# Per-row attention scaling with a ones column, and the second attention ahead of the mixing matrix

## What was changed

- The attention's product is turned round: the numerators, 128 rows at a time, are the stationary operand, and y is the moving one, 258 columns wide. One of its two added columns is ones, so that each row's sum of numerators comes out beside the row's output. e_sum and all that belongs to it goes.
- ScalarE takes the logarithm of that sum, the exponential of its negative, and scales the 128 x 256 block with it, per row, four times for an attention; the blocks alternate between the two banks of ps_a. TensorE turns each block back into one bank (ps_turn), and VectorE adds it to the input with max(out, -bias) + (x + bias), for which ScalarE adds the bias to x beforehand.
- On TensorE, the second attention's first three blocks go ahead of the turns of the mixing matrix. The values go to ps_c, and the similarity matrices are made in four pieces among the projections.
- The lengths come from products with accumulation, the inverse norms are spread by two transposes in place of diag_l and a matmul with ones, and VectorE has a new order of its parts.
- Layers 0 and 1 use one `norm` buffer, layers 2 and 3 another.

```diff
-        norm = sb("norm", [P, CT, N])
+        norms = [sb(f"norm{n}", [P, CT, N]) for n in range(2)]
+        norm_of = [norms[1], norms[1], norms[0], norms[0]]
...
-        y = [split(f"y{a}", [P, NT, C]) for a in range(2)]
+        y = [split(f"y{a}", [P, NT, YC]) for a in range(2)]
...
-        ps_y = [ps_a, ps_c]
+        ps_y = [(ps_a, ps_c), (ps_c, ps_a)]
         ps_keys = [ps_7, ps_6]
-        ps_top = [ps_6[:, 0:P], ps_7[:, C:C + P]]
-        ps_sums = ps_6
-        ps_o = [ps_c, ps_a]
+        ps_top = [ps_6[:, 0:P], ps_c[:, 1, 0:P]]
+        ps_acc = ps_a
+        ps_pv = ps_c
+        ps_turn = ps_6[:, :].rearrange("p (o m) -> p o m", o=CT)
...
+            def attend(a, e, m):
+                if m == 0:
+                    pe.wait_ge(y_lo[a], e + 1)
+                    pe.wait_ge(e_lo_01[a], e + 1)
+                    pe.wait_ge(e_lo_23[a], e + 1)
+                    if a == 0 and later(e - 1):
+                        pe.wait_ge(y_lo[1], e - 1)
+                    if a == 0 and first(e):
+                        pe.wait_ge(setup_lo, 6)
+                if a == 1 and m < 2 and exists(e + 2):
+                    pe.wait_ge(o_scaled[0], 4 * e + 11 + m)
+                if m >= 2:
+                    pe.wait_ge(o_scaled[a], 4 * e + m - 1)
+                acc = ps_acc[:, m % 2, :]
+                for n in range(NT):
+                    rows = [v[:, n, m * P:(m + 1) * P] for v in e_hl[a]]
+                    nc.tensor.matmul(acc[:, 0:YC], rows[0], y[a][0][:, n, :], start=(n == 0), stop=False,
+                                     skip_group_check=True)
+                    nc.tensor.matmul(acc[:, 0:C], rows[0], y[a][1][:, n, 0:C], start=False, stop=False,
+                                     skip_group_check=True)
+                    last = nc.tensor.matmul(acc[:, 0:YC], rows[1], y[a][0][:, n, :], start=False,
+                                            stop=(n == NT - 1), skip_group_check=True)
+                last.then_inc(acc_done[a], 1)
+            def turn_out(a, e, m):
+                if a == 0 and m == 0 and later(e - 1):
                     pe.wait_ge(row_clamped[1], e - 1)
...
+                if a == 1 and m == 0 and exists(e + 2):
+                    pe.wait_ge(x1_done, e + 3)
+                elif a == 1 and m == 0:
+                    pe.wait_ge(row_clamped[1], e + 1)
+                if m == 2:
+                    pe.wait_ge((x1_half, x4_half)[a], e + 1)
+                pe.wait_ge(o_scaled[a], 4 * e + m + 1)
+                for o in range(CT):
+                    last = nc.tensor.transpose(ps_turn[:, o, (m % 2) * P:(m % 2 + 1) * P],
+                                               o_rows[:, m, o * P:(o + 1) * P], ident[:, :])
+                last.then_inc(o_turned[a], 1)
...
+                    values(0, 0, b - 1)
+                if exists(b - 2):
                     spread_query(1, b - 2)
                 if exists(b - 1):
...
+                    values(0, 1, b - 1)
                     spread_norms(b - 1)
...
+                if exists(b):
+                    attend(0, b, 0)
+                    attend(0, b, 1)
+                    turn_out(0, b, 0)
+                    attend(0, b, 2)
+                    turn_out(0, b, 1)
+                    attend(0, b, 3)
                 if first(b):
                     weight_product(7, 1)
                 if exists(b - 1):
...
+                    values(1, 0, b - 1)
+                    values(1, 1, b - 1)
+                if exists(b):
+                    turn_out(0, b, 2)
+                    turn_out(0, b, 3)
+                if exists(b - 2):
+                    attend(1, b - 2, 0)
+                    attend(1, b - 2, 1)
+                    turn_out(1, b - 2, 0)
+                    attend(1, b - 2, 2)
+                    turn_out(1, b - 2, 1)
+                if exists(b - 1):
                     turn_mixing(b - 1)
...
+                if exists(b - 2):
+                    attend(1, b - 2, 3)
+                    turn_out(1, b - 2, 2)
+                    turn_out(1, b - 2, 3)
+                if exists(b - 1):
+                    mix(((0, 0), (0, 1)), b - 1)
...
+            def scale_out(a, e, m):
+                act.wait_ge(acc_done[a], 4 * e + m + 1)
+                if m == 0 and a == 0 and later(e - 2):
+                    act.wait_ge(o_turned[1], 4 * (e - 2))
+                elif m == 0 and a == 0 and later(e):
+                    act.wait_ge(o_turned[0], 4 * e)
+                if m == 0 and a == 1 and exists(e + 2):
+                    act.wait_ge(o_turned[0], 4 * (e + 3))
+                elif m == 0 and a == 1:
+                    act.wait_ge(o_turned[1], 4 * e)
+                acc = ps_acc[:, m % 2, :]
+                nc.scalar.activation(den_log[:, a, m:m + 1], acc[:, C:C + 1], ACT.Ln).then_inc(den_logged[a], 1)
+                act.wait_ge(den_logged[a], 4 * e + m + 1)
+                nc.scalar.activation(den_inv[:, a, m:m + 1], den_log[:, a, m:m + 1], ACT.Exp,
+                                     scale=-1.0).then_inc(den_inverted[a], 1)
+                act.wait_ge(den_inverted[a], 4 * e + m + 1)
+                nc.scalar.activation(o_rows[:, m, :], acc[:, 0:C], ACT.Copy,
+                                     scale=den_inv[:, a, m:m + 1]).then_inc(o_scaled[a], 1)
+            def add_bias(a, e, x_in):
+                act.wait_ge(norm_done[(0, 3)[a]], e + 1)
+                if a == 0 and first(e):
+                    act.wait_ge(setup_load, SMALL_LOADS * 16)
                 for o in range(CT):
...
+                    last = nc.scalar.activation(x_in[:, o, :], x_in[:, o, :], ACT.Identity, bias=bm_col[:, a, o:o + 1])
+                last.then_inc(x_biased[a], 1)
...
+            def lang_lengths(e):
+                dve.wait_ge(gram_done[0], e + 1)
+                if later(e):
+                    dve.wait_ge(norm_clamped, e)
+                for t in range(CT):
+                    last = nc.vector.scalar_tensor_tensor(diag_l[:, t, :], gram_l[:, t, t * P:(t + 1) * P], 1.0,
+                                                          ident[:, :], ALU.mult, ALU.mult, accum_out=norm2[:, t:t + 1])
+                last.then_inc(norms2, 1)
+                dve.wait_ge(norms2, e + 1)
+                if later(e):
+                    dve.wait_ge(norm_inv, e)
+                nc.vector.tensor_scalar_max(norm2_min, norm2, NORM_EPS * NORM_EPS).then_inc(norm_clamped, 1)
+            def grav_lengths(e):
+                dve.wait_ge(gram_done[1], e + 1)
                 if later(e):
                     dve.wait_ge(sq_added, e)
...
                     dve.wait_ge(grav_arg, e)
...
+                for t in range(CT):
+                    last = nc.vector.scalar_tensor_tensor(diag_g[:, t, :], gram_g[:, t, t * P:(t + 1) * P], 0.5,
+                                                          ident[:, :], ALU.mult, ALU.mult, accum_out=half_sq[:, t:t + 1])
+                last.then_inc(diags, 1)
...
+            def add_out(a, e, half, x_in, x_out):
+                columns = slice(half * C, (half + 1) * C)
+                dve.wait_ge(o_turned[a], 4 * e + 2 * half + 2)
+                if half == 0:
+                    dve.wait_ge(x_biased[a], e + 1)
+                if a == 1 and half == 0 and later(e):
                     dve.wait_ge(stored, 16 * e)
...
+                for o in range(CT):
+                    last = nc.vector.scalar_tensor_tensor(x_out[:, o, columns], ps_turn[:, o, :], bm_neg[:, a, o:o + 1],
+                                                          x_in[:, o, columns], ALU.max, ALU.add)
+                last.then_inc(((x1_half, x1_done), (x4_half, x4_done))[a][half], 1)
...
+                if exists(b):
+                    for n in range(NT):
+                        numerators(n, 0, b)
                 if exists(b - 2):
                     h_low(3, b - 2)
                 if exists(b - 1):
-                    gram_diagonals(b - 1)
-                if exists(b):
-                    numerators(0, 0, b)
-                    numerators(1, 0, b)
-                if exists(b - 1):
-                    inverse_norms(b - 1)
-                if exists(b - 2):
-                    queries(1, b - 2)
-                    largest_query(1, b - 2)
-                    shift_queries(1, b - 2)
-                    y_low(1, b - 2)
-                if exists(b):
-                    numerators(2, 0, b)
-                    numerators(3, 0, b)
-                if exists(b):
+                    lang_lengths(b - 1)
+                    grav_lengths(b - 1)
+                if first(b):
                     e_low(0, b)
-                if first(b):
                     weight_low(4)
                     weight_low(5)
                     weight_low(6)
-                if exists(b - 1):
+                if exists(b - 2):
+                    queries(1, b - 2)
+                    y_low_01(1, b - 2)
+                if exists(b) and not first(b):
+                    e_low(0, b)
```

(90 more changed lines are left out.)

341 lines of the change are left out of this document (112 added, 229 removed).

## The program it belongs to

```python
def _L0_gnn_ref(x, wq, wk, wm, bm):          # _L3_gnn_ref is the same
    q = jnp.einsum('c,bcn->bn', wq, x)
    k = jnp.einsum('c,bcn->bn', wk, x)
    scores = q[:, None, :] + k[:, :, None]
    scores = jnp.where(scores > 0, scores, NEG_SLOPE * scores)
    att = jax.nn.softmax(scores, axis=-1)
    agg = jnp.einsum('bcn,bmn->bcm', x, att)
    out = jnp.einsum('oc,bcm->bom', wm, agg) + bm[None, :, None]
    return jax.nn.relu(out)
...
h = jnp.maximum(_layernorm(x, axis=-1), 0.0)
x = x + _L0_gnn_ref(h, L0_gnn_wq, L0_gnn_wk, adj, L0_gnn_bm)
h = jnp.maximum(_layernorm(x, axis=-1), 0.0)
x = x + _L1_gnn_ref(h, adj, ...)             # two similarity matrices z z^T, mixed into K; K @ v @ W_O^T
h = jnp.maximum(_layernorm(x, axis=-1), 0.0)
x = x + _L2_gnn_ref(h, adj, adj, L2_gnn_bias)  # (adj * adj)^T @ h + bias
h = jnp.maximum(_layernorm(x, axis=-1), 0.0)
x = x + _L3_gnn_ref(h, L3_gnn_wq, L3_gnn_wk, adj, L3_gnn_bm)
```

## Where the time went without the edit

| what | before |
|---|---|
| time, median of 3 (lowest to highest) | 2046.67 us (2046.33 to 2047.23) |
| profiled execution: time, span | 2046.53 us, 2044.7 us |
| TensorE busy | 1754.0 us (86%) |
| VectorE busy | 1614.3 us (79%) |
| ScalarE busy | 793.4 us (39%) |
| GpSimd busy | 832.3 us (41%) |
| granted TensorE clock, mean | 0.938 |
| e_sum additions on GpSimd (L1229, L1235, L1237), x192 | 286.7 us |
| e_sum_lo on GpSimd (L1242), x64 | 93.2 us |
| o_buf + x_b on GpSimd (L1261), x32 | 76.5 us |
| diag_l scalings on VectorE (L1015), x64 | 48.0 us, 789 ns each |
| e_lo of one block on VectorE (L846), x32 | 22.9 us, 714 ns each |
| rec scaling of the outputs on VectorE (L1078), x64 | 78.0 us |
| o_buf relu on ScalarE (L746), x128 | 85.4 us |

### One profiled run, no edit

The page is one execution under the profiler, slowest core; times in us unless marked ns, Lnnn a source line. Parts: engine busy times, 40 slices in busy tenths (PEclk is TensorE's granted clock), DMA queues, the critical chain, the costliest instruction groups (busy, mean ns, idle before and its releaser), DMA issues.

```text
span 2044.7 us, 28561 instructions
## 1 busy us (share of the span) xinstructions
PE 1754.0 (86%) x10324; PEld 1524.8 (75%) x10324; DVE 1614.3 (79%) x2780; ACT 793.4 (39%) x1389; POOL 832.3 (41%) x710
## 2 busy tenths in 40 slices
PE   6798888888888898888898888898888898888885
PEld 4677777777777777777787777787777787777773
DVE  5588888887888887888887888877888877888863
ACT  3333344443344443344443344443334443434432
POOL 1233444443444443444443444443444443443433
PEclk9999999999999999999999999999999999999997
DMA  3000000000000000000000000000000000000000
GB/s 103 11 11 21 22 21 12 10 21 21 21 21 10 11 21 21 21 21 6 14 21 21 21 21 2 19 21 21 21 21 0 21 21 21 21 21 1 21 11 21
DMA packets 21939, 38.74 MB, mean 19 GB/s; under 512 B 3089, under 2 KB 3345, under 8 KB 21905
## 3 DMA queue, kind: packets, MB, share of 16 engines
q1 hardware_dynamic: 21904, 38.29, 5.3%
HBM read 21.50 MB, written 16.78 MB: 19 GB/s over the span
## 4 chain that ended last, share of the span: by engine, by line
issue 49%; POOL 29%; DVE 14%; PE 5%; ACT 2%; POOLq 1%; DMA 0%; SPq 0%; DVEq 0%; ACTq 0%
POOL e_sum L1237 5%; POOL e_sum_lo L1242 4%; POOL e_sum L1235 4%; POOL o_buf L1261 4%; POOL rstd L1255 3%; POOL var_eps L1250 2%; POOL x_b L1293 2%; DVE norm L928 2%; POOL e_sum L1229 2%; DVE y_lo L846 2%; DVE q_rel L961 2%; POOL lengths L1270 2%; DVE e_full L974 1%; DVE diag_l L1015 1%; DVE stats L897 1%
## 5 line engine op out<-in xcount | busy, mean ns | idle before, releaser
L1250 POOL TENSOR_TENSOR var_eps<-mean_var,eps_col 128x2 f32<-128x2 f32 x128 | 51.8, 405 | 381.5 <-DVE mean_var L904 378.3
L928 DVE TENSOR_SCALAR norm<-x_a,mean_var,rstd 128x512 f32<-128x512 f32 x128 | 121.9, 993 | 61.8 <-POOL rstd L1255 61.8
L1261 POOL TENSOR_TENSOR o_buf<-o_buf,x_b 128x1024 f32<-128x1024 f32 x32 | 76.5, 2390 | 217.0 <-ACT o_buf L746 217.0
L974 DVE TENSOR_SCALAR e_full<-w_row,exp_s,exp_q 128x512 f32<-128x512 f32 x256 | 161.0, 653 | 3.9 <-ACT w_row L695 3.3
L1220 POOL TENSOR_TENSOR e_lo<-e_full,e_hi 128x512 fp32r<-128x512 f32 (+1 forms) x64 | 117.7, 1839 | 109.8 <-ACT e_hi L704 109.8
L1242 POOL TENSOR_TENSOR e_sum_lo<-e_sum,e_sum_hi 128x512 fp32r<-128x512 f32 x64 | 93.2, 1456 | 148.9 <-ACT e_sum_hi L713 148.9
L539 PE MATMUL ps<-ident,mix_l 128*128 128x128 f32 x128 | 34.7, 424 | 137.6 <-DVE mix_l L1067 137.6
L759 ACT ACTIVATE h_b_hi<-norm 128x1024 fp32r<-128x1024 f32 x64 | 67.9, 1061 | 216.7 <-DVE norm L928 216.7
L362 PE MATMUL ps_a<-e_hi,y_hi 128*128 128x512 f32 x256 | 134.3, 524 | 6.9 <-POOL e_lo L1220 6.9
L539 PEld LDWEIGHTS ps<-ident,mix_l 128*128 128x128 f32 x128 | 22.3, 211 | 151.1 <-DVE mix_l L1067 151.0
L746 ACT ACTIVATE o_buf<-o_buf,bm_col 128x512 f32<-128x512 f32 x128 | 85.4, 718 | 121.9 <-DVE o_buf L1078 121.9
(11 more groups left out here) (212 smaller groups left out, 6167.3 us busy)
## 6 DMA issues: line engine op xcount, KB each, us to landing
x_a<-in_x SPq DMA_DIRECT2D x32, 512.0 KB, 3.5
out<-o_buf SPq DMA_DIRECT2D x32, 512.0 KB, 3.3
x_b<-in_L_gnn_W_lang SPq DMA_DIRECT2D x1, 1024.0 KB, 6.2
e_full<-in_L_gnn_W_O SPq DMA_DIRECT2D x1, 1024.0 KB, 9.0
o_buf<-in_L_gnn_W_grav SPq DMA_DIRECT2D x1, 1024.0 KB, 11.3
x_a<-in_L_gnn_W_V SPq DMA_DIRECT2D x2, 256.0 KB, 9.6
w_row<-in_adj SPq DMA_DIRECT2D x1, 256.0 KB, 3.6
bias_row<-in_L_gnn_bias SPq DMA_DIRECT2D x1, 256.0 KB, 6.8
```

What stands on the lines that cost most here:

```text
L928: last = nc.vector.tensor_scalar(norm[:, t, :], x_in[:, t, :], mean_var[:, layer, t, 0:1], rstd[:, layer, t:t + 1], ALU.subtract, ALU.mult)
L974: done = nc.vector.tensor_scalar(e_full[:, n, :], w_row[:, a, :], exp_s[:, a, n:n + 1], exp_q[:, a, n:n + 1], ALU.mult, ALU.max)
L1261: nc.gpsimd.tensor_tensor(o_buf[:, 1, :, :], o_buf[:, 1, :, :], x_b[:, k, :, :], ALU.add).then_inc(x4_done, 1)
```

## A guess before measuring

TensorE's waits, chiefly for VectorE's last mix_l, were taken as what to shorten: 2046.7 - 137.6 (wait) - 60 (slow matmuls) + 35 (added work) + 40 (new waits), about 1924 us; predicted 1920 us, range 1855 to 1990.

## Timing with the edit

Run time went down by 4.2%.

The changed kernel takes 1961.17 us (median of 4, 1959.14 to 1961.38), the kernel before 2046.5 us on the same chip: a ratio of 0.9584, interval 0.9568 to 0.9601, or 85.3 us less.

A forecast was written before the change was run, and what follows sets the result against it.

The forecast's parts named there:

- The main cause: Closing mix_l pair on VectorE: 2.83 us while GpSimd added e_sum, against 0.42 us for one same-size operation earlier.
- Most of 137.6 and 60 goes: TensorE's mix_l wait (137.6 us) and slow matmuls behind it (60 us) mostly go, VectorE being 6 to 8 us earlier.
- The two diag_l scalings and the one-block e_lo: Work taken off VectorE: two scalings of 0.79 us and one e_lo of 0.71 us, helping it reach the mixing sum earlier.
- The order of attention and turns: On TensorE, second attention ahead of the mixing matrix's turns; the forecast's sum has no term for it.
- TensorE's added work, 35 us: Sixteen turns at no more than 0.12 us come, four sum matmuls of 0.23 us go: plus 1 to 1.3 us a body.
- New waits, "1 to 1.5 us a body, 40 us": Two accumulator banks with ScalarE's three dependent steps per block, and the turned output's single bank, add 40 us of waits.
- The way to slower: First attention's last turns wait for VectorE's half-output addition behind the mixing sum; if VectorE isn't earlier, about 2140 us; slower 0.10.

## Afterwards

### Why the prediction was right

1920 us was forecast, in a range of 1855 to 1990, and 1961 us was measured, 85 us less than before. The side and the mechanism of the gain were right; the gain of 126 us was too large by 41 us, and the shares of its causes were wrong. That the number came so near is partly luck: what the removed sums are worth was put too low, and what the new form costs too low as well.

- **The main cause.** The change takes away GpSimd's additions for e_sum (each attention's sums of its numerators), and they had lengthened VectorE's operations. The old kernel with those additions cut to 8 of 512 columns, the rest of the sums a constant, and nothing else changed, took 1788.6 us in place of 2045.8 us; VectorE, with the same operations, was busy for 186 us less. The changed kernel with such additions put back into buffers that nothing reads took 2128.3 us in place of 1961.2 us, with VectorE busy for 134 us more. VectorE's last two operations on the mixing matrix (the mix_l pair), for which TensorE waited, show it by themselves: 2.83 us before, 0.88 us after, 2.85 us with the additions put back. So 257 us were to be had from the sums in the old kernel, part of them (VectorE's wait for the inverted sums, 90.1 to 18.3 us) from the shorter chain, where the forecast had 198 us for the wait and the slow matmuls behind it; between that kernel and the changed one lie 172 us.
- **"Most of 137.6 and 60 goes", the wait for mix_l and the slow matmuls behind it: right.** The wait is gone, and the mean granted clock rose from 0.938 to 0.977. In the old kernel ten matmuls behind that wait start 0.43 us apart (granted clock 0.50, which is 1.2 GHz) and those after them 0.23 us (1.00, 2.4 GHz), as priced. But VectorE reaches the end of the mixing sum 4.3 us earlier in a body, not 6 to 8 (6.0 us in the old kernel with the sums cut); the mix_g pair in front still runs beside GpSimd's e_lo (2.79 us before, 2.75 us after).
- **The two diag_l scalings and the one-block e_lo as part of VectorE's relief: wrong.** With both cut on top of the sums the old kernel took 1788.8 us, against 1788.6 us without. Two thirds of the scalings' 1.5 us was the same company of GpSimd: a pair took 0.48 us once the sums were cut. The e_lo did take its 0.7 us (714 ns, and 680 ns with the sums cut), but VectorE then waited as much longer for ScalarE just behind it.
- **The order of attention and turns**, which the sum gave no price of its own: it is worth nothing once the sums are gone. With the turns put back in front of the second attention the changed kernel took 1960.7 us.
- **TensorE's added work, 35 us: right in sum.** It was to be offset by 60 us of faster matmuls, a net of -25 us; TensorE's busy time fell by 28.7 us. Busy time times mean clock, an estimate of the work at full speed, went from 1645 us (1754.0 x 0.938) to 1686 us (1725.3 x 0.977), 40 us more. The new turns cost what they were priced at, no more than 0.12 us each: in the body of the trace a pair that stands between the attention's matmuls puts these off by 0.22 us. Doing the sixteen output turns of a body twice added 64.3 us of busy time and 40 us to the time.
- **New waits, "1 to 1.5 us a body, 40 us": the mis-sized term.** With -137.6 the forecast was 98 us less waiting; TensorE's idle time fell by 58.6 us. The missing 39 us are nearly the whole error, and they are a difference of two larger ones. The two sources that the estimate named came out near its price: 25.1 us of waiting for ScalarE's scaled blocks and 13.5 us for the bank of the turned output, 38.6 us together. But the waits that came or grew are 150 us in all: diag_g 46.7 us more, e_lo 32.7, h_b_lo 17.0 and z_g_lo 15.1 us more were not in it; and waits for qk_col, q_max and y_lo that shrank by 74 us were not in it either.
- **What the estimate overlooked most** is what the change does to GpSimd's remaining work. GpSimd's e_lo of the first attention (the low parts of its numerators) became twice as wide (1.27 us before, 3.12 us in the bodies looked at), and VectorE's clamp of two columns now falls beside it (161 to 1763 ns), with the diagonal that TensorE waits for behind it (47.5 us in all). Moving the clamp behind the diagonal brought 39.2 us; narrowing e_lo again brought 32.8 us. Both act on the same wait; whether they add up was not tested. The bank of the turned output was not it: with another block of attention put between, which moved the waits at that place, the time stayed at 1960.0 us.
- **The way to slower**, that VectorE isn't earlier and the turned output waits behind the mixing sum: it did not happen, since the sums were gone. With the sums put back it did: TensorE waited 104.6 us for that addition, and 2128 us came out where the forecast had named 2140 us. The path was the one named; that the numbers agree so well is luck, since the wait was 3.5 us a body and not 4.4 us and then 2 us more, and the rest of the 167 us lies in slower matmuls (TensorE's busy time 64.8 us higher) and other waits.

What stays open: the 172 us that lie between the old kernel without the sums and the changed kernel are 114 us more waiting of TensorE (118.0 to 232.1 us) and 58 us more busy time (1667.3 to 1725.3 us). The held clamp accounts for 33 to 39 us of them; what the sixteen turns a body cost was only measured by adding as many again (40 us). The other waits, for z_g_lo, e_lo, h_b_lo and ScalarE's blocks, were not isolated; reordering TensorE's parts moved such waits into others in both runs that tried it. The kernel with the sums cut leaves out work that a result needs, so 172 us is a distance between two times and not a saving that was there to take.

The Trainium skill, GPSIMD Engine Reference, section Specifications, says that GpSimd's interfaces to SBUF are shared with VectorE, with contention for VectorE's operations of two SBUF inputs and for those in a two-port mode. The traces agree: mix_l, with two SBUF inputs, went from 0.88 to 2.85 us for a pair with the sums put back, while the addition of the output, with one input in PSUM, took 0.86 us beside a GpSimd operation and 0.87 us without. By the Trainium skill, VectorE: DVE Perf Modes, section Mode 2×_2P, that mode takes both ports for one SBUF input; the clamp has one SBUF input and was held, which fits, but no run here shows the mode itself.

### What to carry to other kernels

Before pricing a change by what it removes from the engine that is late, see what runs beside that engine's operations: compare the mean of one form with the shortest of its own size, and if the long ones lie beside GpSimd work, price the GpSimd work. Then look at where the GpSimd work that remains, or grows, will fall: even an operation of two columns waits there for a whole large one, so it should not stand ahead of something on which TensorE depends. And a wait that disappears from a view is no gain until the time says so; here two reorderings each shrank or emptied a wait and gained nothing.

### What the runs showed of the hardware

- The length of a held VectorE operation follows GpSimd's operation and not its own size. The clamp of two columns, 161 ns before, took 1.80 us and ended 0.02 us after GpSimd's e_lo of 3.12 us, and with that e_lo narrowed to 2.04 us it took 0.72 us and again ended 0.02 us after it; in the same body the mix_g pair ended at 1033.27 us, 0.15 us after GpSimd's next e_lo.
- GpSimd's own operations grow too: its e_lo of 1024 columns had a mean of 2405 ns in the old kernel (second attention only) and 2829 ns in the changed one (both attentions), where the bodies looked at have 2.60 us for the second attention and 3.12 us for the first; that of 512 columns had 1273 ns in the old kernel and 1997 ns in the changed one with e_lo narrowed again. The first attention's e_lo starts 0.33 us after a VectorE operation with two SBUF inputs (h_b_lo, 1.22 us) in the changed kernel, wide or narrowed, and meets none at its start in the old one; that this is the reason was not tested.
- The busy shares did not show this: GpSimd was busy for 41% of the span and VectorE for 79%, and yet cutting 298 us of GpSimd's busy time (832.3 to 534.7) shortened the kernel by 257 us.
- TensorE's clock fell behind some waits and not behind others: 0.50 (1.2 GHz) from 1015.4 to 1020.5 us in the old kernel, behind a wait of 4.38 us, and 0.50 from 1019.4 to 1022.0 us in the changed one, behind a wait of 1.43 us; one body earlier the same four matmuls ran at full pace behind the same place (1.13 us in place of 2.07 us).
